# Start of a causal attention on Trainium2: remainders and copies move off VectorE, maxima are taken further ahead, and filler products stand between them

### What does this kernel compute?

```python
x = x + attn(gru(x, cond))        # 16 heads, 4 key/value heads, causal
x = x + ffn(adaln(x, cond))       # top 2 of 8 experts of rank 64

# attn, cut:
q, k, v = x_pos @ Wq.T, x_pos @ Wk.T, x_tok @ Wv.T
q = rotate(q, q_phase_angle)
att = q @ k.T / sqrt(64) + slope * (query - key)
att = softmax(where(key <= query, att, -inf))
out = (att @ v) @ Wo.T
```

### What does the change do?

- ScalarE writes `mine_hi` from a bank of its own, while VectorE writes `mine_lo`.
- For sides 2, 3 and 4 (a key side, two value sides) ScalarE also writes the whole f32 result to SBUF (into tensors that are not used until later), and GpSimd subtracts there. VectorE no longer touches these sides.
- The two VectorE copies of high parts become DMAs.
- `beside` has (3, 3, 2, 2, 2, 2, 1, 1, ...) maxima behind the tiles in place of (3, 3, 2, 0, 1, 1, 2, 1, 1, 1, 1, 1, 1, 2, 2, 1, 2, ...). Both have 25 in the first 17. The row of tile 3 comes ahead of its maxima, and the first row of group 1 a tile earlier.
- Through tile 3, three filler products stand ahead of each maximum, and twelve ahead of the row of the second half.
- In the recurrent part, four products of 512 columns move from behind the last fine pass into its first.

```diff
-            return (0, 1, 2) if s >= 4 else (0, 0, 0)
+            return (0, 2, 2) if s >= 4 else (0, 0, 0)
...
+    LOW_BY_POOL = (2, 3, 4)
...
-    COPIED = 2
-    moved_sides = [j for j, (kind, _, _) in enumerate(sides) if kind != "v"][COPIED:]
+    moved_sides = [j for j, (kind, _, _) in enumerate(sides) if kind != "v"]
...
-    for n, count in enumerate((3, 3, 2, 0, 1, 1, 2, 1, 1, 1, 1, 1, 1, 2, 2, 1, 2) + (1,) * (PER_GROUP * (GROUPS - 2) - 5)):
+    for n, count in enumerate((3, 3, 2, 2, 2, 2, 1, 1, 1, 1, 1, 1, 1, 1, 1, 1, 1) + (1,) * (PER_GROUP * (GROUPS - 2) - 5)):
...
-    beside[3] += [("row", 1)]
+    beside[3] = [("row", 1)] + beside[3]
     for g in range(1, GROUPS):
-        beside[PER_GROUP * (g - 1) + (9 if g == 1 else 8)].append(("row", 2 * g))
+        beside[PER_GROUP * (g - 1) + 8].append(("row", 2 * g))
...
     def run_pool(pool, redo=False):
...
+        def side_remainder(j):
+            kind, n, c = sides[j]
+            for e in range(parts[j]):
+                pool.wait_ge(side_hi, read_before[j] + parts[j] + e + 1)
...
+                G.tensor_tensor(to, of, high, ALU.subtract).then_inc(side_rest, 1)
...
+        REST_AT = {0: 3, 2: 4}
...
         peaks(0)
+        side_remainder(2)
         for t in range(len(tiles)):
...
+            if t in REST_AT:
+                side_remainder(REST_AT[t])
...
     def run_act(act, redo=False):
...
+            if j in LOW_BY_POOL:
+                for e in range(parts[j]):
+                    A(*((whole_of(j), bank[:, :]) if kind == "v" else (whole_of(j)[:, e, :], bank[HD * e:HD * (e + 1), :])), ACT.Copy,
+                      scale=1 / WSCALE).then_inc(side_hi, 1)
...
+        act.wait_ge(mine_sums, 1)
+        A(mine_hi[:, :], mine_banks[0][:, 0:ROWS], ACT.Copy).then_inc(mine_set, 1)
...
     def run_dve(dve, redo=False):
...
-        for h, mine in enumerate((mine_hi, mine_lo)):
-            V.tensor_copy(mine[:, :], mine_bank[:, ROWS * h:ROWS * (h + 1)]).then_inc(mine_set, 1)
+        V.tensor_copy(mine_lo[:, :], mine_banks[1][:, 0:ROWS]).then_inc(mine_set, 1)
...
-            if j in moved_sides:
-                return
-            if kind == "k":
-                V.tensor_copy(k_b[HD:P, 2 * n:2 * n + 2, at], k_a[0:HD, 2 * n:2 * n + 2, at]).then_inc(side_copied, 1)
-            elif kind == "q":
-                V.tensor_copy(q_b[0:HD, n, :, :, :], q_a[0:HD, n, :, :, :]).then_inc(side_copied, 1)
...
-        for j in range(1, AHEAD):
-            side_low(j)
+        side_low(1)
         for t in range(len(tiles)):
             take(beside[t])
-            if t - 1 in SIDE_AT:
+            if t - 1 in SIDE_AT and SIDE_AT[t - 1] not in LOW_BY_POOL:
                 side_low(SIDE_AT[t - 1])
...
     def run_pe(pe, redo=False):
...
-        def take(ops):
+        def take(ops, warm=False):
             for op, i in ops:
+                if warm:
+                    keep_warm(12 if op == "row" else 3, o_bank[0][0])
                 (maximum if op == "max" else row)(i)
...
-            take(beside[t])
+            take(beside[t], warm=t <= LAG)
```

More of the change, by code:

```diff
@@ L1600, in attention_phase @@
     y_bank, out_bank, h_bank, w_bank, l_bank, turn_bank = m_bank, m_bank, s_bank, o_bank[1], o_bank[0][0], o_bank[0][1]
-    mine_bank = m_bank[1]
+    mine_banks = (m_bank[1], m_bank[0])
     def by_tile(bank, tiles):
@@ L1610, in attention_phase @@
     mixture_split = sem("mixture_split")
-    side_sums, side_hi, side_lo, side_copied = sem("side_sums"), sem("side_hi"), sem("side_lo"), sem("side_copied")
+    side_sums, side_hi, side_lo, side_rest = sem("side_sums"), sem("side_hi"), sem("side_lo"), sem("side_rest")
     peak_sums, peak_done, peak_joined, peak_set = sem("peak_sums"), sem("peak_done"), sem("peak_joined"), sem("peak_set")
@@ L1636, in attention_phase, with whole_of, highs_done, bank_read @@
     PARTS = {"k": 2, "q": 2, "v": 1}
-    parts_before = [sum(PARTS[kind] for kind, _, _ in sides[:j]) for j in range(len(sides) + 1)]
-    COPIED = 2
-    moved_sides = [j for j, (kind, _, _) in enumerate(sides) if kind != "v"][COPIED:]
+    LOW_BY_POOL = (2, 3, 4)
+    parts = [PARTS[kind] for kind, _, _ in sides]
+    read_before = [sum(n * (1 + (j in LOW_BY_POOL)) for j, n in enumerate(parts[:i])) for i in range(len(sides) + 1)]
+    low_before = [sum(n for j, n in enumerate(parts[:i]) if j not in LOW_BY_POOL) for i in range(len(sides) + 1)]
+    rest_before = [sum(n for j, n in enumerate(parts[:i]) if j in LOW_BY_POOL) for i in range(len(sides) + 1)]
+    moved_sides = [j for j, (kind, _, _) in enumerate(sides) if kind != "v"]
+    def whole_of(j):
+        return hidden[0:HD, :, :, :].rearrange("p e m q -> p e (m q)") if sides[j][0] == "k" else mixed[:, sides[j][1], :, :].rearrange("p m q -> p (m q)")
+    def highs_done(engine, j):
+        engine.wait_ge(side_hi, read_before[j] + parts[j])
+    def bank_read(engine, j):
+        if j in LOW_BY_POOL:
+            engine.wait_ge(side_hi, read_before[j + 1])
+        else:
+            engine.wait_ge(side_lo, low_before[j + 1])
+    def lows_done(engine, j):
+        engine.wait_ge(side_lo, low_before[j + 1])
+        if rest_before[j + 1]:
+            engine.wait_ge(side_rest, rest_before[j + 1])
     side_moved = sem("side_moved")
@@ L1713, in move_side @@
         kind, n, c = sides[j]
-        if i:
+        if i >= 2:
             engine.wait_ge(side_moved, 16 * i)
         at = slice(HALF_T * c, HALF_T * (c + 1))
-        engine.wait_ge(side_hi, parts_before[j + 1])
+        highs_done(engine, j)
         if kind == "k":
@@ L1733, in clear @@
         for signal, value in ((mine_sums, 1), (mine_set, 2), (late_split, LATE_PARTS), (mixture_split, MIXTURE_PARTS), (side_sums, len(sides)),
-                              (side_hi, parts_before[-1]), (side_lo, parts_before[-1]), (side_copied, COPIED), (side_moved, 16 * len(moved_sides)),
+                              (side_hi, read_before[-1]), (side_lo, low_before[-1]), (side_rest, rest_before[-1]), (side_moved, 16 * len(moved_sides)),
                               (peak_sums, maxima_done), (peak_done, maxima_done), (peak_joined, GROUPS), (peak_set, UNITS), (row_turned, UNITS), (row_set, UNITS),
@@ L1743, in run_sync @@
     def run_sync(sp):
+        sp.wait_ge(ends_set, 1)
         for i in range(len(moved_sides)):
@@ L1770, in peaks @@
                             ).then_inc(peak_set, 1)
+        def side_remainder(j):
+            kind, n, c = sides[j]
+            for e in range(parts[j]):
+                pool.wait_ge(side_hi, read_before[j] + parts[j] + e + 1)
+                if kind == "v":
+                    to, of, high = v_lo[:, 2 * n:2 * n + 2, :, 0:HD], whole_of(j).rearrange("p (a g d) -> p a g d", a=2, g=GROUPS), v_hi[:, 2 * n:2 * n + 2, :, 0:HD]
+                else:
+                    at = slice(HALF_T * c, HALF_T * (c + 1))
+                    to, of, high = k_b[0:HD, 2 * n + e, at], whole_of(j)[:, e, :], k_a[0:HD, 2 * n + e, at]
+                G.tensor_tensor(to, of, high, ALU.subtract).then_inc(side_rest, 1)
         LATE_FROM = 8
+        REST_AT = {0: 3, 2: 4}
         late = low_parts()
         peaks(0)
+        side_remainder(2)
         for t in range(len(tiles)):
@@ L1904, in side_low @@
             for e in range(PARTS[kind]):
-                dve.wait_ge(side_hi, parts_before[j] + e + 1)
+                dve.wait_ge(side_hi, read_before[j] + e + 1)
                 if kind == "v":
@@ L2062, in side @@
             if j >= AHEAD:
-                pe.wait_ge(side_lo, parts_before[bank_before(j) + 1])
+                bank_read(pe, bank_before(j))
                 if SIDE_AT_TILE[j] >= PER_GROUP:
@@ L2094, in maximum @@
             if i % PER_MAX in (0, HALF_NB):
-                pe.wait_ge(side_hi, parts_before[needs(g, qb // HALF_NB) + 1])
+                highs_done(pe, needs(g, qb // HALF_NB))
             dst, width = bank_of(turns.index(("max", i))), max_width(i)
@@ L2119, in score @@
             if kb == 0:
[L2120 to L2124, removed]
+                lows_done(pe, needs(g, half))
+                pe.wait_ge(side_moved, 16 * max(2, sum(j <= needs(g, half) for j in moved_sides)))
             if t >= 2:
@@ L2143, in use @@
             if g == 0 and kb % 2 == 0:
-                pe.wait_ge(side_lo, parts_before[sides.index(("v", max(kb // 2, half), 0)) + 1])
+                lows_done(pe, sides.index(("v", max(kb // 2, half), 0)))
             if kb == 0 and g:
-                pe.wait_ge(side_lo, parts_before[max(j for j, i in enumerate(SIDE_BANK) if i == 4 + 2 * (g % 2) + half and SIDE_AT_TILE.get(j, 0) <= t) + 1])
+                bank_read(pe, max(j for j, i in enumerate(SIDE_BANK) if i == 4 + 2 * (g % 2) + half and SIDE_AT_TILE.get(j, 0) <= t))
             pe.wait_ge(probs_split, t + 1)
@@ L2236, in run_pe @@
             for s in range(STRIPES):
-                mm = MM(mine_bank[:, ROWS * h:ROWS * (h + 1)].rearrange("p (b j a) -> p b a j", b=NB, j=KEY_CHUNKS), kept.select[:, s, :],
```

(3 more changed lines are left out.)

### What did one profiled run look like?

One profiled execution on the slowest core, in us unless ns is written; L12 is line 12 of the kernel. 1 busy time (PEld: TensorE's weight loads), 2 busy tenths in 40 slices (PEclk: granted clock), 3 DMA queues, 4 the chain that ended last, 5 costly groups with the idle time before them and its releaser, 6 DMA issues.

```text
span 254.5 us, 7206 instructions; the slowest of 8 cores (251.7 to 254.5 us)
## 1 busy us (share of the span) xinstructions
PE 215.4 (85%) x2793; PEld 151.9 (60%) x2793; DVE 184.4 (72%) x559; ACT 169.6 (67%) x443; POOL 106.9 (42%) x193
## 2 busy tenths in 40 slices
PE   0087899999898999998888898886996998999992
PEld 0024556665565888777776777553664565668872
DVE  4538987777867699997777777589588875772672
ACT  2557777788787667744537952656896878797560
POOL 0435000002532000286554555104589999989220
PEclk9999999999999999999999999999999999999999
DMA  3789800000000000000000000000011010000001
GB/s 56 240 232 297 238 0 0 3 0 4 0 5 0 3 0 3 1 3 3 3 0 3 4 3 4 0 21 3 22 23 41 4 23 0 4 3 3 3 4 52
DMA packets 8318, 8.30 MB, mean 33 GB/s; under 512 B 2454, under 2 KB 6614, under 8 KB 8278
## 3 DMA queue, kind: packets, MB, share of 16 engines
q1 hardware_dynamic: 7440, 6.99, 10.4%
q10 hardware_dynamic: 838, 0.79, 1.0%
HBM read 6.73 MB, written 0.26 MB: 27 GB/s over the span
## 4 chain that ended last, share of the span: by engine, by line
PE 28%; ACT 15%; DVE 13%; issue 4%; DVEq 0%; ACTq 0%
PE gru_bank L1282 7%; PE gru_bank L1485 3%; ACT off L786 3%; DVE peak L1926 3%; ACT k_a L675 3%; ACT probs L1848 2%; PE att_bank L2155 2%; ACT probs_hi L1849 2%; PE att_bank L2130 2%; PE att_bank L2181 2%; PE att_bank L2099 2%; PE att_bank L2131 2%; ACT q_a L1822 1%; ACT k_a L1820 1%; PE att_bank L2291 1%
## 5 line engine op out<-in xcount | busy, mean ns | idle before, releaser
L1783 POOL TENSOR_TENSOR probs_lo<-probs,probs_hi 128x512 f16<-128x512 f32 (+3 forms) x48 | 43.9, 933 | 10.0 <-ACT probs_hi L1849 8.9
L1926 DVE TENSOR_REDUCE peak<-att_bank 128x1 f32<-128x512 f32 (+3 forms) x48 | 25.5, 554 | 11.9 <-PE att_bank L2102 8.1
L1848 ACT ACTIVATE probs<-att_bank 128x512 f32<-128x512 f32 (+3 forms) x48 | 23.8, 497 | 9.1 <-PE att_bank L2133 8.1
L786 ACT ACTIVATE off<-gru_bank 128x128 f16<-128x128 f32 x32 | 8.9, 278 | 24.8 <-PE gru_bank L1485 21.6
L1849 ACT ACTIVATE probs_hi<-att_bank 128x512 f16<-128x512 f32 (+3 forms) x48 | 23.9, 497 | 0.0
L1234 PE MATMUL gru_bank<-xT_hi,w_hi 128*128 128x512 f16 x24 | 8.8, 524 | 13.7 <-DVE xT_hi L841 13.7
L2099 PE MATMUL att_bank<-k_a,q_a 67*128 67x512 f16 (+3 forms) x48 | 15.3, 329 | 3.8 <-DVE peak L1926 2.9
L1101 DVE SCALAR_TENSOR_TENSOR off_rh<-gru_bank,by_r 128x128 f16<-128x128 f32 x32 | 9.3, 291 | 11.7 <-PE gru_bank L1282 11.7
L2130 PE MATMUL att_bank<-q_a,k_a 97*128 97x512 f16 (+3 forms) x48 | 15.8, 329 | 2.2 <-ACT probs_hi L1849 1.4
L2131 PE MATMUL att_bank<-q_b,k_b 128*128 128x512 f16 (+3 forms) x48 | 15.7, 326 | 0.0
L1282 PE MATMUL gru_bank<-off,w_hi 128*128 128x64 f16 x128 | 9.3, 195 | 5.6 <-ACT off L786 3.2
(11 more groups left out here) (356 smaller groups left out, 763.2 us busy)
## 6 DMA issues: line engine op xcount, KB each, us to landing
xT<-in_xT SPq DMA_DIRECT2D x2, 512.0 KB, 9.2
wo_raw<-in_woT SPq DMA_DIRECT2D x2, 512.0 KB, 8.8
w_raw<-in_W ACTq DMA_DIRECT2D x1, 512.0 KB, 10.5
w_raw<-in_W SPq DMA_DIRECT2D x1, 512.0 KB, 4.0
wq_raw<-in_wqT SPq DMA_DIRECT2D x1, 512.0 KB, 6.4
w_raw<-in_w1T SPq DMA_DIRECT2D x1, 512.0 KB, 7.4
w_raw<-in_w2T SPq DMA_DIRECT2D x1, 512.0 KB, 10.0
k_b<-k_a SPq DMA_DIRECT2D x3, 128.0 KB, 2.4
```

Of the source, the lines that this page charges most:

```text
L786: A(off[:, :, :], off_at(l), ACT.Copy).then_inc(off_set, 1)
L1783: G.tensor_tensor(tile_view(probs_lo[r], t), tile_view(probs[r], t), tile_view(probs_hi[r], t), ALU.subtract).then_inc(probs_split, 1)
L1848: A(tile_view(probs[r], t), tile, ACT.Exp, scale=SCORE_SCALE)
L1926: V.tensor_reduce(peak[:, c, g, qb:qb + 1], m_bank[turns.index(("max", i)) % 2][:, 0:max_width(i)], AX.X, ALU.max).then_inc(peak_done, 1)
```

### What were the times without the change?

| | before |
|---|---|
| time, median of three runs | 256.75 us (256.64 to 257.61) |
| the profiled execution: its time; span of its slowest core | 256.9 us; 254.5 us |
| TensorE busy | 215.4 us (85%) |
| VectorE busy | 184.4 us (72%) |
| ScalarE busy | 169.6 us (67%) |
| GpSimd busy | 106.9 us (42%) |

### Faster or slower?

The edit cost 1.1% of the run time.

The changed kernel takes 259.98 us (median of four runs, 259.35 to 260.96) against 256.76 us before. The ratio is 1.011, with a 95% interval of 1.0065 to 1.0154: it is slower by 3.2 us. Its fastest run (259.35) lies above the slowest of before (257.61). All ratios in this document leave out runs in which one die was slower at a lower clock: one of the kernel before (265.94 us) and two of the kernel with only the counts of maxima put back (273.85 and 275.43 us).

The account below looks back on a forecast made before the run. The prediction took VectorE to bound the start of attention, with TensorE taking its place after the change. Its terms, +0.4 - 1.2 - 0.1, gave about -0.9 us: 255.9 us, range 254.2 to 257.3.

Parts of the forecast that it names:

- TensorE would take VectorE's place: Start of attention: fillers plus useful work total 7.4 us on TensorE, so the row comes about when it did.
- 36 fillers at 0.11 us: Ahead of the second half's row: 24 fillers before the eight maxima and 12 before the row, about 4 us.
- useful work: TensorE's own work between the second half's first score and its row product: 3.4 us, busy 4.03 less overlap.
- -0.5 to +0.5: Start of attention: the stretch gives nothing back, a change of -0.5 to +0.5 us.
- 1.2 us of gain from maxima taken further ahead: Around 190 to 196 us: four maxima taken earlier remove the row's 1.05 us wait; gain counted as 1.2 us.
- a cut of the gain from 2 to 1.2 us: From 190 to 196 us: up to 2 us of TensorE idle time, counted 1.2 because GpSimd is busy 5.67 of 6.
- The next score after the second row product: Two maxima and six more fillers ahead of it, 1 us, cover the row's latency and cost about 0.4 us.
- Taking work off VectorE: Start of attention: VectorE binds, busy 5.46 of 6 us; the change takes 2.8 us of its work out.
- The start of the first score: Start of attention: it hardly moves, set by TensorE's fillers, GpSimd's peaks and ScalarE's row.
- The four products of the recurrent part: Moved within the recurrent part, they fill little idle time: 0 to -0.3 us, entered as -0.1.
- The way to the other side: Fillers make TensorE 2 us late before the second half's scores; near-full GpSimd blocks the later gain: 258.2 us; slower 0.15.

### Why was the prediction wrong?

The prediction was 255.9 us, a gain of 0.9; the kernel took 259.98, a loss of 3.2 us. Intervals below run between "row products", the small products in which TensorE turns the maxima of a half into a row, on cores whose clock stayed full. From the first of them to the end of the loop over tiles the kernel lost 3.7 us.

**The main cause is the fillers.** With the 42 fillers alone taken out of the changed kernel it took 257.43 us, 2.6 us less, and the interval from the first to the second row product 8.26 us instead of 11.53. The prediction saw that TensorE would take VectorE's place there, but it sized 36 fillers at 0.11 us, 4 us in all, with 3.4 us of useful work, and so found that the second row product would come when it had. The useful work was sized nearly right (3.6 us). The fillers cost 5.9 us: a group of three between other products takes 0.55 us, because about 0.1 us is lost on either side of the group. The price of 0.11 was read from a run of eight in a row, where that loss hardly shows. This mis-sized term is what made that interval 2.15 us longer than before (11.53 against 9.38), where -0.5 to +0.5 was forecast.

**The second cause is the order of the maxima and rows,** the list that says behind which tile each maximum and each row product stands. The prediction counted 1.2 us of gain from maxima taken further ahead, since the wait of 1.05 us ahead of the fourth row product would go. It went, and two others came: 1.28 us behind that product, for a maximum that stands in VectorE's queue behind three operations which judge whether the recurrent part has settled (the verdict), and, some 8 us earlier, 1.04 us for ScalarE's copy of the third row, which comes a tile earlier in the new list and right behind 1.2 us of key copies. The second to fifth row product took 26.90 us against 25.34. With the old order put back, moved work and 36 of the 42 fillers staying, they took 25.22 us. That is +1.6 us where -1.2 was forecast, the step that failed by the most. The step was to take a wait that the profile shows as time that can be had, without asking which wait ends next. Putting back alone the counts of maxima behind each tile gave 1.2 us, the row's place alone 0.6 us. With the verdict moved to nine tiles later the wait of 1.28 us went, but TensorE then waited 1.1 us for GpSimd, and only 0.4 us was gained. The traces show why GpSimd is late. It works in order and scales the next half's maxima where the list has them; taken earlier, they made it stand still for 3.65 us (0.59 with the old order). In the 19 us behind the second row product it did 13.15 us of work (15.35 with the old order), and in the 8 us after that it was busy 7.84 us (7.50). The prediction said that GpSimd is near its limit there, and counted it as a cut of the gain from 2 to 1.2 us; that the new list itself would hold GpSimd up was missing. That this is the rest of the 1.2 us that the counts cost is read from the traces, and no run shows it alone.

**The next score after the second row product** was to pay 0.4 us for two maxima and six more fillers ahead of it. It comes 1.96 us behind that product against 1.19 before, so 0.8 us was paid, but by tile 15 this is made up (18.86 us behind that product against 18.94).

**Taking work off VectorE was a gain,** as the prediction's start, that VectorE binds this stretch, lets one expect. The moved work with neither fillers nor new order took 255.37 us, 2.0 us under the kernel before (ratio 0.9922, 0.9895 to 0.9949). But the 2.8 us taken off VectorE shortened the first interval by only 1.1 us (9.38 to 8.26), as VectorE and TensorE still waited for each other's maxima. The start of the first score did not move, as forecast: it comes 1.98 us behind the first row product in both kernels.

**The parts add up.** On cores at full clock, from the first row product to the end of the loop, the moved work gives 0.6 us, the fillers cost 3.0 us and the order 1.7 us (1.3 us where there are no fillers); together they cost 4.4 us, and 3.7 are left.

**The four products of the recurrent part** were to give 0 to 0.3 us. Attention starts at 158.11 us in the mean of eight cores against 158.32, and at 157.99 to 158.39 in the six other kernels that have them, while the eight cores of one kernel lie up to 3.6 us apart: nothing that can be told from zero.

**The way to the other side** that the prediction named was that fillers make TensorE 2 us late, that GpSimd keeps the later gain from being taken, and that 258.2 us comes of it. It happened in its first half, to 0.15 us. It was held too unlikely, and the order's own loss was missing from it.

**The clock is not the cause.** In the changed kernel four of eight cores fell to half clock for some microseconds between 196 and 206 us, two of them the slowest; before, six of eight did between 170 and 198 us, though not the slowest one, whose clock was read. The intervals above are from cores that stayed at full clock, and these show the whole 3.7 us. A core's fall costs 0.6 to 1.9 us after and 0.9 to 1.15 before, and so spreads the times more than it moves them.

### What carries over to other kernels?

Price filler products by the group and with what is lost at both ends, in a chain where TensorE has no slack left after the fillers: take the loss of a fallen clock from the trace first (here 1.2 us on some cores) and put no more in than that. When a wait ahead of one product is removed by reordering, look up the next in-order entry of every engine in that stretch: a short operation that was hidden in the old wait stands on the path in the new order, and an engine that follows the same list can be made to wait early and be late where it is full. And split a change of several parts before judging it: the part that gained (0.8%) was hidden by two that lost.

### What did the runs show of the hardware?

A short VectorE operation grew when a GpSimd operation ran beside it. The squares with which VectorE judges the recurrent part take 0.29 us in all eight cores of the kernel before and 1.03 to 1.04 us in all eight of the changed kernel, on the same 128x126 elements. In the changed kernel they start at 195.17, inside a GpSimd subtraction from 194.90 to 196.06, and end at 196.20, 0.14 us behind it (core 1). With the third row product alone put back by a tile they take 0.92 us and end 0.15 us behind such a subtraction; with the verdict moved to nine tiles later they take 0.40 us. Before, in core 6, they run from 194.75 to 195.04, between two GpSimd subtractions:

```profile
194.05 0.67 POOL L1760 TENSOR_TENSOR woT_lo<-wo_raw,woT_hi 128x256 f16<-128x256 f32 x1
...
194.75 0.29 DVE L433 SCALAR_TENSOR_TENSOR miss_sq<-miss 128x126 f32<-128x126 f32 x1
...
195.22 0.91 POOL L1783 TENSOR_TENSOR probs_lo<-probs,probs_hi 128x384 f16<-128x384 f32 x1
```

The Trainium skill, page "SBUF — State Buffer", section "SBUF: two separate sides", says that GpSimd and VectorE share a pair of ports as an exclusive lock, and that a VectorE operation with two inputs in SBUF has to wait for a GpSimd operation on SBUF that began first. The trace agrees in the main: these squares read SBUF twice, and they end just behind the subtraction. But a full wait and then 0.29 us of work would end them 0.29 us behind it and not 0.14, so some of their work had been done. VectorE's reductions, which read PSUM, keep their time beside GpSimd work (0.56 us for 128x384 both before and after).

Half clock followed on idle TensorE. In core 4 of the kernel without the fillers it was busy 1.00 of the 2 us from 174 us on; in the next 2 us windows it was full and the granted clock 0.69 and 0.50, the lower of the two levels (1.2 GHz). The Trainium skill, page "TensorE: Matmul & The Clock Gate", section "What's actually happening", has the low clock as the default that activity releases; the trace agrees in that the clock fell behind idle time and came back under load. That it fell on three of eight cores in one stretch, with the same instructions on all eight, was not expected; core 0 was busy 1.00 of the same 2 us too, and stayed at 1.00.
